# A gated output projection and an expert router joined into one pipeline over token blocks

## What was changed

The two stages become one, `stage_back`, of eleven steps written out one by one. Step s has the gate of block s, the projection of block s-1, the normalising and transposing of block s-2 and the logits of block s-3. The moments are finished per block, so ScalarE takes a square root in each step between its SiLUs. Residual tokens are held in two buffers of one block and no longer all at once; the transposed normed tokens have two buffers, with one buffer (xn) ahead of them; the gate has two PSUM banks where it had four. The best experts are searched in three parts: blocks 0 to 3 in step 7, blocks 4 and 5 in step 10, blocks 6 and 7 at the end. The loads of the expert weights are issued two at a time in steps 2 to 6, only the two with unwritten gaps are cleared first, and they are split from step 7 on. Additions and kept lines (blank lines and what only moved are left out):

```diff
+    def __init__(self, sc, name, items, padded=None):
         self.items = items
+        self.padded = [label for label, _, _, _ in items if padded is None or label in padded]
         self.raws = [sc.sb(f"{name}_{label}", list(hi.shape)) for label, hi, _, _ in items]
         self.loaded = [sc.sem(f"{name}_{label}_loaded") for label, _, _, _ in items]
         self.zeroed, self.hi_done, self.lo_done = (
             sc.sem(f"{name}_{n}") for n in ("zeroed", "hi_done", "lo_done"))
     def zero(self, pool):
+        for (label, _, _, _), raw in zip(self.items, self.raws):
+            if label in self.padded:
+                pool.memset(raw[:], 0.0).then_inc(self.zeroed, 1)
+    def load(self, sp, first=0, end=None):
+        for i, (label, _, _, loads) in list(enumerate(self.items))[first:end]:
+            if label in self.padded:
+                sp.wait_ge(self.zeroed, self.padded.index(label) + 1)
             for where, src in loads:
                 sp.dma_start(self.raws[i][where], src).then_inc(self.loaded[i], 16)
...
+def stage_back(nc, d, keep, expert_items):
...
+        expert_w = Weights(sc, "we", expert_items, ("bu", "bg"))
...
+        sg = [sc.sb(f"sg{k}", [P, BLK]) for k in range(2)]
+        x_sb = [sc.sb(f"x{k}", [P, TPB, DM]) for k in range(2)]
...
+        xn = sc.sb("xn", [P, TPB, DM])
...
+        PARTS = ((0, 4), (4, 6), (6, 8))
...
+        ps_g = [sc.bank(f"ps_g{k}") for k in range(2)]
...
+        LASTSTEP = NBLK + 3
...
+            load_y(0)
+            out_w.load(sp)
+            load_x(0)
+            sp.dma_start(ident[:], d["ident"]).then_inc(small_in, 16)
+            sp.dma_start(rank[:], d["rank"]).then_inc(small_in, 16)
+            route_w.load(sp)
+            for s in range(LASTSTEP + 1):
+                if live(s + 1):
+                    load_y(s + 1)
+                if s == 0:
+                    load_x(1)
+                if live(s - 2):
+                    m = s - 2
+                    sp.wait_ge(x_done, 2 * (m + 1))
+                    sp.dma_start(d["x1"][:, m * TPB:(m + 1) * TPB, :], x_sb[m % 2][:]).then_inc(x1_out[m % 2], 16)
+                    if live(s):
+                        load_x(s)
+                if live(s - 3):
+                    m = s - 3
+                    sp.wait_ge(hi_done, m + 1)
+                    sp.dma_start(d["x2h"][m], f32(x2h[m % 2][:])).then_inc(x2_out[m % 2], 16)
+                    sp.wait_ge(lo_done, m + 1)
+                    sp.dma_start(d["x2l"][m], f32(x2l[m % 2][:])).then_inc(x2_out[m % 2], 16)
+                if 2 <= s < 7:
+                    expert_w.load(sp, 2 * s - 4, 2 * s - 2)
+            for p in range(len(PARTS)):
+                store_part(p)
+            for k in range(2):
+                sp.wait_ge(x2_out[k], 32 * (NBLK // 2))
+                sp.wait_ge(x1_out[k], 16 * (NBLK // 2))
+            sp.wait_ge(out, 16 * (4 + 2 * len(PARTS)))
...
+            def gate(n):
+                cols = slice(n * BLK, (n + 1) * BLK)
+                for ct in range(CT):
+                    at_least(pe, sg_done, CT * n + ct - 1)
+                    for kt in range(KT):
+                        last = three_passes(pe, ps_g[ct % 2][:], wg_h[:, kt, ct * P:(ct + 1) * P],
+                                            wg_l[:, kt, ct * P:(ct + 1) * P], xh[:, kt, cols], xl[:, kt, cols],
+                                            kt == 0, kt == KT - 1)
+                    last.then_inc(g_done, 1)
...
+            def turn_part(p):
+                a, b = PARTS[p]
+                pe.wait_ge(sg_done, CT * NBLK)
+                at_least(pe, soft_exp, p)
+                pe.wait_ge(top_done, 2 * (p + 1))
+                for c in range(CPS):
+                    last = pe.transpose(ps_g[0][0:4 * (b - a), c * P:(c + 1) * P],
+                                        top[p][:, c, :, :].rearrange("p r s -> p (r s)"), ident[:])
+                last.then_inc(topT_done, 1)
+                at_least(pe, hot_copied, p)
+                pe.wait_ge(hot_done, 2 * (p + 1))
+                for g in range(a // 2, b // 2):
+                    last = pe.transpose(ps_g[1][:, (g - a // 2) * P:(g - a // 2 + 1) * P],
+                                        hot[:, g * 8:(g + 1) * 8, :, :].rearrange("p t r e -> p (t r e)"), ident[:])
+                last.then_inc(hotT_done, 1)
+            for s in range(LASTSTEP):
+                if live(s):
+                    gate(s)
+                if live(s - 3):
+                    logits(s - 3)
+                if s == NBLK:
+                    turn_part(0)
+                if live(s - 1):
+                    project_out(s - 1)
+                if live(s - 3):
+                    turn_logits(s - 3)
+                if live(s - 2):
+                    turn(s - 2)
+            turn_part(1)
+            turn_part(2)
         @block.scalar
         def _(act):
+            out_w.split_hi(act)
+            route_w.split_hi(act)
...
+            for s in range(LASTSTEP):
+                if live(s):
                     for ct in range(CT):
+                        act.wait_ge(g_done, CT * s + ct + 1)
+                        at_least(act, u_done, CT * s + ct - 1)
+                        act.activation(sg[ct % 2][:], ps_g[ct % 2][:], ACT.Silu).then_inc(sg_done, 1)
+                if live(s - 2):
+                    act.wait_ge(var_ready, s - 1)
+                    act.activation(rstd[s % 2][:], rstd[s % 2][:], ACT.Sqrt).then_inc(root_done, 1)
+                if live(s - 3):
+                    act.wait_ge(l_done, s - 2)
+                    at_least(act, lt_done, s - 3)
+                    act.activation(lgT[:], ps_l[:], ACT.Copy).then_inc(lT_done, 1)
+                if live(s):
+                    at_least(act, o_done, 2 * (s - 1))
                     for ct in range(CT):
+                        act.wait_ge(u_done, CT * s + ct + 1)
+                        act.activation(u_h[s % 2][:, ct, :], yb[s % 2][:, ct, :], ACT.Copy).then_inc(uh_done, 1)
+                if live(s - 2):
+                    m = s - 2
+                    act.wait_ge(tr_done, m + 1)
+                    at_least(act, l_done, m - 1)
+                    at_least(act, x2_out[m % 2], 32 * (m // 2))
+                    for kt in range(KT):
+                        last = act.activation(x2h[m % 2][:, kt, :], ps_t[kt][:], ACT.Copy)
+                    last.then_inc(hi_done, 1)
+                if s == NBLK - 1:
+                    expert_w.split_hi(act, 0, 4)
+                if s == NBLK:
+                    soften(0)
+                    expert_w.split_hi(act, 4, 6)
+                if s == NBLK + 1:
+                    expert_w.split_hi(act, 6, None)
+            soften(1)
+            soften(2)
         @block.gpsimd
         def _(pool):
+            out_w.zero(pool)
+            route_w.zero(pool)
+            expert_w.zero(pool)
+            for s in range(NBLK):
+                k = s % 2
+                pool.wait_ge(y_in[k], 128 * (s // 2 + 1))
+                for ct in range(CT):
+                    pool.wait_ge(sg_done, CT * s + ct + 1)
+                    pool.tensor_tensor(yb[k][:, ct, :], yb[k][:, ct, :], sg[ct % 2][:], ALU.mult
+                                       ).then_inc(u_done, 1)
+            expert_w.split_lo(pool)
         @block.vector
         def _(v):
+            out_w.split_lo(v)
+            route_w.split_lo(v)
...
+            def normalise(m):
+                k = m % 2
+                v.wait_ge(root_done, m + 1)
+                v.reciprocal(rstd[k][:], rstd[k][:]).then_inc(rstd_done, 1)
+                v.wait_ge(rstd_done, m + 1)
+                at_least(v, tr_done, m)
+                for q in range(TPB):
+                    last = v.tensor_scalar(xn[:, q, :], x_sb[k][:, q, :], mean[k][:, q:q + 1], rstd[k][:, q:q + 1],
+                                           ALU.subtract, ALU.mult)
+                last.then_inc(xn_ready, 1)
+            def residual(m):
+                k = m % 2
+                v.wait_ge(x_in[k], 16 * (m // 2 + 1))
+                for b in range(2):
+                    v.wait_ge(o_done, 2 * m + b + 1)
+                    two = x_sb[k][:, 2 * b:2 * b + 2, :]
+                    v.tensor_tensor(two, ps_o[b][:].rearrange("p (q d) -> p q d", q=2), two, ALU.add).then_inc(x_done, 1)
+                for q in range(TPB):
+                    v.wait_ge(x_done, 2 * m + q // 2 + 1)
+                    v.bn_stats(st[k][:, q, :], x_sb[k][:, q, :]).then_inc(stats_done, 1)
+                v.wait_ge(stats_done, TPB * (m + 1))
+                v.tensor_tensor(mean[k][:], st[k][:, :, 1], st[k][:, :, 4], ALU.add).then_inc(moment_step, 1)
+                v.tensor_tensor(rstd[k][:], st[k][:, :, 1], st[k][:, :, 4], ALU.subtract).then_inc(moment_step, 1)
+                v.wait_ge(moment_step, 6 * m + 2)
+                v.tensor_scalar(mean[k][:], mean[k][:], 0.5, None, ALU.mult).then_inc(moment_step, 1)
```

(228 more changed lines are left out.)

243 lines of the change are left out of this document (16 added, 227 removed).

## The program it belongs to

```python
# ... Y: what the mixer's scan gives, [tokens, 512]; gate: a projection of layernorm(x)
Y = Y * silu(gate)
x = x + Y @ W_out.T
x2 = layernorm(x)
gate_logits = x2 @ gate_w.T                      # 8 experts
topw, sel = top_k(gate_logits, 2)
topw = softmax(topw, axis=1)                     # over the 256 tokens of a sequence
for e in range(8):
    c = sum(where(sel == e, topw, 0))
    h_e = silu(x2 @ w_up.T + lora_up(e)) * (x2 @ w_gate.T + lora_gate(e))
    # ... mixed and projected down
out = x + experts
```

## Where the time went without the edit

| | before |
|---|---|
| median of three runs | 2055.57 us |
| the profiled execution, its span | 2063.75 us, 2062.0 us |
| TensorE busy, share of the span | 1905.9 us, 92% |
| VectorE busy | 1521.6 us, 74% |
| GpSimd busy | 1228.2 us, 60% |
| ScalarE busy | 1083.5 us, 53% |

### Its profile

The page is one execution under the profiler, slowest core; times in us unless marked ns, Lnnn a source line. Parts: engine busy times, 40 slices in busy tenths (PEclk is TensorE's granted clock), DMA queues, the critical chain, the costliest instruction groups (busy, mean ns, idle before and its releaser), DMA issues. The chain is left out here.

```text
span 2062.0 us, 33808 instructions
## 1 busy us (share of the span) xinstructions
PE 1905.9 (92%) x11718; PEld 1682.1 (82%) x11718; DVE 1521.6 (74%) x2468; ACT 1083.5 (53%) x1881; POOL 1228.2 (60%) x1730
## 2 busy tenths in 40 slices
PE   3773999999999999999999999999896599999997
PEld 3772888888888888888888888888795488888886
DVE  5995778778778778778778778777456387777775
ACT  3664556566566656656556556565433243333332
POOL 2553666666666666666666666665444176666664
PEclk9886999999999999999999999999997799999998
DMA  3335334333334233333343443440656411111210
GB/s 105 122 133 159 94 73 95 87 75 85 85 78 81 86 81 74 89 85 74 88 85 73 90 85 71 71 85 14 166 158 234 126 38 60 58 59 57 60 38 21
DMA packets 138565, 180.34 MB, mean 87 GB/s; under 512 B 43665, under 2 KB 83889, under 8 KB 138417
## 3 DMA queue, kind: packets, MB, share of 16 engines
q1 hardware_dynamic: 138416, 178.44, 35.0%
HBM read 135.64 MB, written 42.76 MB: 87 GB/s over the span
## 5 line engine op out<-in xcount | busy, mean ns | idle before, releaser
L604 POOL TENSOR_SCALAR mix_dec<-mix_cum,c_cumT 128x256 f32<-128x256 f32 (+1 forms) x1024 | 417.3, 428 | 397.3 <-DVE mix_ps_c L770 388.9
L644 PE MATMUL mix_ps_c<-mix_bc 128*128 128x128 f32 (+1 forms) x3072 | 547.9, 271 | 1.5 <-DVE mix_m_l L779 1.1
L762 DVE TENSOR_TENSOR mix_bc<-mix_ps_p,mix_bc 128x512 fp32r<-128x512 f32 x512 | 346.8, 687 | 191.3 <-ACT mix_bc L725 124.0
L644 PEld LDWEIGHTS mix_ps_c<-mix_bc 128*128 128x128 f32 x3072 | 459.6, 190 | 19.0 <-issue 3.2
L732 ACT ACTIVATE mix_m_h<-mix_ps_c 128x384 fp32r<-128x384 f32 x512 | 249.5, 492 | 412.2 <-DVE mix_ps_c L770 411.9
L73 PE MATMUL mix_ps_p<-m_xh,mix_w_h 128*128 128x512 f32 x1024 | 400.7, 391 | 14.6 <-DVE mix_w_l L739 10.7
L74 PE MATMUL mix_ps_p<-m_xl,mix_w_h 128*128 128x512 f32 x1024 | 400.8, 391 | 0.0
L75 PE MATMUL mix_ps_p<-m_xh,mix_w_l 128*128 128x512 f32 x1024 | 400.4, 391 | 0.0
L610 POOL TENSOR_TENSOR mix_dec<-mix_dec,mix_mask 128x512 f32<-128x512 f32 x256 | 332.2, 1298 | 21.3
L770 DVE TENSOR_TENSOR mix_ps_c<-mix_ps_c,mix_dec 128x384 f32<-128x384 f32 x512 | 283.9, 560 | 66.6 <-PE mix_ps_c L644 66.0
L779 DVE TENSOR_TENSOR mix_m_l<-mix_ps_c,mix_m_h 128x384 fp32r<-128x384 f32 x512 | 274.1, 549 | 22.4 <-ACT mix_m_h L732 4.7
(11 more groups left out here) (239 smaller groups left out, 3251.4 us busy)
## 6 DMA issues: line engine op xcount, KB each, us to landing
mix_cum<-cum_scratch SPq DMA_DIRECT2D x64, 1024.0 KB, 9.2
vT_scratch<-e_vs SPq DMA_DIRECT2D x16, 512.0 KB, 3.0
val_scratch<-e_vtok SPq DMA_DIRECT2D x16, 512.0 KB, 2.7
mix_w_raw<-w_bc SPq DMA_DIRECT2D x32, 256.0 KB, 4.4
mix_vst<-val_scratch SPq DMA_DIRECT2D x128, 64.0 KB, 6.9
mix_vT<-vT_scratch SPq DMA_DIRECT2D x64, 128.0 KB, 2.9
y_scratch<-mix_yst SPq DMA_DIRECT2D x64, 128.0 KB, 2.5
out_yb<-y_scratch SPq DMA_DIRECT2D x64, 128.0 KB, 2.9
```

The costliest lines, as they stand in the source:

```text
L604: last = pool.tensor_scalar(dec[t % 3][:, s, c * SEQ:c * SEQ + w], cum[i % 3][:, j, s * SEQ + c * P:(s + 1) * SEQ], ncumT[:, tile, g * GH ...
L644: return pe.matmul(ps_c[:, s, c * SEQ:c * SEQ + SEQ - c * P], bc[t % 2][:, keys, 0, own], bc[t % 2][:, queries, 1, seen], start=c == 1 and ...
L762: v.tensor_tensor(bc[t % 2][:, 1, b, :], ps_p[(2 * t + b) % PB][:], f32(bc[t % 2][:, 0, b, :]), ALU.subtract).then_inc(bl_done, 1)
```

## Expected

TensorE's work was taken as the floor, 122 us; with 13 for filling, 2 for slips, 8 for the search and 20 for the end it made 165 against 161, about 4 us more: 2060 us, range 2046 to 2070.

## Timing with the edit

The kernel needs nearly the same time, 0.5% more.

The changed kernel has a median of 2067.34 us (nine runs, 2061.70 to 2073.43) against 2056.61 us for the kernel before (nine runs beside it): the ratio is 1.005 with a 95% interval of 1.0036 to 1.0064, so 0.5% slower. In a second set of runs it was 2067.26 us, ratio 1.0048 (1.0030 to 1.0065). The profiled execution took 2070.35 us, its span 2068.6 us.

The account below looks back on a forecast made before the run.

Parts of the forecast that it names:

- A block costs TensorE 15.3 us: Merged pipeline: gate and projection matmuls 11.0 us, plus transposes and logit matmuls, make 15.3 a block, 122 for eight.
- the eight transposes: TensorE's routing work in each block of the merged pipeline: 1.9 us of the 15.3 forecast for a block.
- 2 us for slips: Pipeline steps: VectorE's splits, normalising, residual and moments last about as long as TensorE's work, adding 2 us.
- ScalarE's first wait: Start: ScalarE waits for output weights behind eight loads of y and for the router's weights; filling costs 13 us, before 8.
- The search ahead of a residual in step 7: First expert search, estimated at 4 us, stands before a residual; step 8 has no gate to cover it: 8 us.
- The end, after the last projection: Residual, moments, normalising, transposes, split, logits, two searches and stores in series: 29 us, 9 of them in the floor.
- the floor: Merged pipeline: TensorE's work for eight blocks at 15.3 us each, 122 us, to which four terms are added.

## Review

### Why the prediction was right in direction and too small in size

The forecast was 4 us slower, 2060 us, in a range up to 2070; measured were 10.7 us more, 2067.34 us, ratio 1.005 (1.0036 to 1.0064).

**The main cause is the start of the merged stage.** The eight loads of the mixer's result are issued ahead of the output weights, and ScalarE splits the router's weights before its first SiLU; the first projection then starts 26.4 us after the first gate matmul and not 18.3. With the output weights loaded first and the router's split put into step 1, and nothing else changed, it starts after 19.5 us and the kernel takes 2059.18 us, ratio 1.0019 (1.0006 to 1.0031): 8.2 of the 10.7 us by the medians, 6.4 by the ratios (0.0031 of 2057). In the trace of the changed kernel the first SiLU is 5.4 us later: 3.2 us because the output weights arrive later, and 2.2 us for the wait for the router's weights (1.81) and their split (0.42); the two were not run apart. With the first expert search also moved from ahead of block 6's residual to ahead of block 7's, it takes 2054.67 us, ratio 0.9990 (0.9976 to 1.0004), level with the kernel before. The second move alone gave 1.1 us, within the noise (2066.25, ratio 1.0043, 1.0027 to 1.0059); beside the first it gave 4.5. The second cause is GpSimd's work on the expert weights beside VectorE, treated below: left out alone, it gave 6.2 us. No run has both causes removed.

Step by step:

- *A block costs TensorE 15.3 us once the routing runs beside the projection, 122 us for eight.* The right mechanism, priced too high: the first SiLUs of successive steps stand 14.5 us apart (1511.64, 1526.16, 1540.71), and that holds the slips too. The term too large was the eight transposes, 1.9 us by a row taken after 10.45 us of idle TensorE; in the full pipeline they take 1.04 to 1.09. For eight blocks 14.5 us make 116.
- *VectorE's own loop is about as long as TensorE's work, so 2 us for slips.* The reason was wrong: in mid-pipeline VectorE is busy for 8.7 of the 14.5 us of a step and stands idle for 5.7 in one piece. TensorE's slip is 0.3 us a step, 1.8 in six steps, and it is a wait for ScalarE's SiLU, so the size came out right by luck.
- *ScalarE's first wait lengthens the filling by 5 us.* The right cause, too small: 8.1. The SiLU is 5.4 us later. The trace shows what may make up the other 2.7: TensorE stands for 10.0 us, the next gate matmul takes 0.80 us where one after a wait of 1.76 us took 0.50 before, the granted clock up to the first projection averages 0.67 (0.80 before), and ScalarE waits 2.53 us for the next gate. No experiment shows this part: with the start reordered the way from the first SiLU to the first projection is still 12.7 us (12.3 in the changed kernel, 9.6 before), there with a wait of 7.94 us of GpSimd for the mixer's result.
- *The search ahead of a residual in step 7 costs 8 us.* The mechanism was right. With GpSimd's low halves left out, the search takes 3.7 us (forecast 4) and TensorE waits 8.6; the rest of that wait is the residual, statistics, moments and split behind the search. The kernel as changed waits 14.6 and 11.4 us in two traces. The missing term is GpSimd: ScalarE's high halves of the expert weights let it start its low halves in that very step, and VectorE's operations stand until GpSimd's end (3.53 us beside one of 3.42). Without that work the kernel takes 2061.10 us, ratio 1.0024 (1.0011 to 1.0037), 6.2 less than the changed one beside it (2067.26).
- *The end, after the last projection, takes 29 us.* Measured 31.3, and 28.6 without GpSimd's work. Of the 29 the forecast put 9 into the floor; at the pace of the full pipeline the TensorE work there comes to about 5.7 us, an estimate from mid-pipeline rows (0.43 us for four logit transposes, 0.86 for eight transposes, 1.41 for six logit matmuls). So what it adds to the floor is 25.6 us, not 20. TensorE's share of it runs at a mean granted clock of 0.57 between 1600 and 1625 us.
- *Not foreseen:* block 7's load of the mixer's result is issued behind nine loads and stores, six of them of expert weights (from 1541.49 to 1548.09 us), and GpSimd waits 11.9 us for it. The step comes about 2 us later than its rhythm (block 7's first low half at 1564.17, 16.6 us after block 6's at 1547.59, instead of 14.5). VectorE works without a pause from there to the low halves that TensorE waits for, so most of these 2 us are part of the 14.6 us wait.
- *Sum.* The forecast had 165 us from the first load to the experts' first load, 161 before; the profiled execution took 173.6. Floor and slips are 116 us where 124 was forecast, 8 less. Filling is 15.4 where 13 was (the first projection after 26.4 us, where the two gates in front of it would fill about 11 by an estimate, 48 matmuls 0.23 us apart as in the full pipeline), the search's wait 14.6 where 8 was, the end 25.6 where 20 was: 14.6 more together. That is 6.6 of the 8.6 us missed; 2.0 stay without a term. That the time fell inside the range is in part luck, for a floor 8 us too high covered more than half of what the other terms lacked.

On GpSimd the Trainium skill, "GPSIMD Engine Reference", section Specifications, says that its SBUF interfaces are shared with VectorE, with contention for VectorE instructions with two SBUF inputs or in a two-port mode. The trace agrees: the products and comparisons of two SBUF tensors wait (3.53 and 2.53 us), the reduction of one between them takes its usual 0.29 us while GpSimd works. Operations on one tensor wait as well (2.74 and 3.31 us in two other traces); whether they run in a two-port mode no run shows.

What stays open: how much the search's place alone costs in the timed runs. Behind the first projection the traces say 3.7 and 7.9 us alone and 4.8 beside the other repair, the medians 1.1 and 4.5. Two things vary from run to run: where GpSimd's operations fall (the same search took 9.7 and 4.2 us in two traces of the same code), and the first projection itself (24.7 to 27.5 us in five traces of kernels with the same start).

### What to carry to other kernels

When two stages become one, read what each engine must finish before its first useful operation: a load queued behind eight others and a split that is needed only three steps later cost 6 to 8 of the 10.7 us here. Look also at where the moved work goes: the merge took 33.7 us off the tail, but it put 20 us of TensorE work into a stretch in which TensorE was already busy all the time (79.06 of 79.10 us), so even with both repairs the pipeline is only level with the kernel before. A serial piece on an engine that is not the limit (a search on VectorE) is free only where the limiting engine has work queued past it, so it doesn't belong in the step after which that work runs out. And when work is moved between steps, look at what VectorE and GpSimd would then do at the same time; moving the splits one step later removed the collision from the search, put it on the last block's normalising, and made the kernel slower, 2071.61 us against 2067.34.

### What the runs showed of the hardware

- A VectorE operation that needs 0.29 us can last until a GpSimd operation ends: 3.53 us beside 3.42 and 2.53 us beside 2.93. Tiny ones are hit too, 2.74 and 3.31 us for four elements in each partition (0.17 undisturbed).
- After its wait of 14.6 us TensorE's router matmuls of 512 columns take 0.63 us each, where in the full pipeline they take 0.40; the granted clock is 0.50 while they run (1582.75 to 1585.48 us), the level of 1.2 GHz, and 1.00 in the full pipeline (1500 to 1525), the level of 2.4 GHz.
- Alternating SiLU and square root costs ScalarE two table loads of 1.28 us in each step that has both. In mid-pipeline they fit into its idle time: TensorE waits 0.3 us for the SiLU in a step.
